# Linear attention and ternary feed-forward block: the key bias leaves TensorE, key tiles run earlier, and two tiles of the second feed-forward product are cut in halves

## The edit

In the prologue the bias stays on TensorE. From half 0 on, it is no longer a matmul. VectorE adds the bias while it takes the keys out of PSUM (`key_rows`). ScalarE makes two relus and an exp of them from SBUF (`exp_keys`), and GpSimd adds the two parts (`make_k`), where VectorE took a maximum before. All four key/value tiles are projected ahead of the output projection; the last `feed_2` tile of half h-2 moves behind it, and the second query projection moves behind the turns of the gelu rows. The state sums of key tiles 2 and 3 move from before `feed_1` to after its second tile. `feed_2` tiles 1 and 2 of half h-1 run as four half tiles after `feed_1` tiles 2, 3, 5 and 7, where they ran whole after tiles 1 and 3. The k-v product `make_kv` moves from before `feed_1` to VectorE's work of `feed_1` tile 3. The exp of the second query chunk gets a place of its own in `attn`, so `make_z` waits only for the first one. The bias rows are loaded a second time, spread over all partitions (`bk_all`).

```diff
-        exp_q = z[:].rearrange("p t e -> p (t e)").rearrange("p (c s) -> p c s", c=EC)
+
+        def exp_q(h, c):
+
+            rows = z[:, 2:4] if h.n < 2 and c == 1 else attn[:, 0:2] if c == 1 else z[:, 0:2]
+            return rows.rearrange("p t e -> p (t e)")
+
...
                 rows.then_inc(x_bo_made, 1)
 
+            def make_k(h, t):
+
+                pool.wait_ge(exp_k_made, h.at(NT, t + 1))
+                pool.tensor_tensor(k_sb[:, t], exp_k[:, t % 2], k_sb[:, t], ALU.add).then_inc(k_made, 1)
+
             pool.wait_ge(rows_loaded, 48)
             rows_plus_bo(Half(0))
...
 
             def half(h):
+                if h.n < NH - 2:
+                    make_k(h.ahead(2), 0)
+                    make_k(h.ahead(2), 1)
+                    make_k(h.ahead(2), 2)
                 power1(h)
+                if h.n < NH - 2:
+                    make_k(h.ahead(2), 3)
                 pool.wait_ge(r1_made, h.at(4, 4))
                 if h.n >= 1:
...
@@ -554,17 +573,20 @@
                     if first and w is wkv_lo:
                         pe.wait_ge(w_lo_made, 2)
                     for ec in range(EC):
-                        pe.matmul(M[bank][:], xt[:, ec, t * P:t * P + P], w[:, ec], start=(k == 0), stop=False)
+                        mm = pe.matmul(M[bank][:], xt[:, ec, t * P:t * P + P], w[:, ec], start=(k == 0),
+                                       stop=(not bias and k == 3 * EC - 1))
                         k += 1
                 if first:
                     pe.wait_ge(prep, PREP_BK)
-                pe.matmul(M[bank][:, 0:E], ones_r[:], bk_parts[:], start=False, stop=True).then_inc(m_filled, 1)
-
-            def sum_state(h, kv_drained, tiles=range(NT)):
+                if bias:
+                    mm = pe.matmul(M[bank][:, 0:E], ones_r[:], bk_parts[:], start=False, stop=True)
+                mm.then_inc(m_filled, 1)
+
+            def sum_state(h, keys_made, count, tiles=range(NT)):
 
                 if h.par == 0 and h.n >= 2 and 0 in tiles:
                     pe.wait_ge(kv_made, (h.n // 2) * 2 * EC + 2 * EC * h.lap)
-                pe.wait_ge(m_drained, kv_drained)
+                pe.wait_ge(keys_made, count)
                 for t in tiles:
                     for c in range(EC):
                         first = h.par == 0 and t == 0
...
-                    feed_2(h.ahead(-2), NT - 1, mu)
+                if near:
+                    project_kv(1, mu)
                 attend(h, 2, tu)
                 attend(h, 3, tu)
                 attn_drained = tu.first + tu.k
                 if near:
-                    project_kv(1, mu)
-                    first_keys_drained = mu.first + mu.k
+                    project_kv(2, mu)
                 pe.wait_ge(t_drained, attn_drained)
                 for c in range(EC):
                     turn(tu, [(t, attn[:, t, c * P:c * P + P]) for t in range(NT)])
                 a_turned = tu.first + tu.k
                 if near:
-                    project_q(h.ahead(2), 1, fu)
+                    project_kv(3, mu)
                 if late:
                     turn_gelu(h.ahead(-1), 1, 0, tu)
                 pe.wait_ge(t_drained, a_turned)
                 if h.n == 0:
                     pe.wait_ge(w_lo_made, 3)
                 project_o(tu)
+                if h.n >= 2:
+                    feed_2(h.ahead(-2), NT - 1, mu)
                 if late:
                     for t in range(1, NT):
                         turn_gelu(h.ahead(-1), 1, t, tu)
                 if near:
-                    for t in range(2, NT):
-                        project_kv(t, mu)
-                    kv_drained = mu.first + mu.k
+                    project_q(h.ahead(2), 1, fu)
                 if h.n == 0:
                     w2_times_rows(tu)
                 if near:
-                    sum_state(h.ahead(2), first_keys_drained, range(0, 2))
+                    sum_state(h.ahead(2), k_made, h.at(NT, 2), range(0, 2))
                 h_turned = turn_z(h, tu)
                 if late:
                     feed_2(h.ahead(-1), 0, mu)
-                if near:
-                    sum_state(h.ahead(2), kv_drained, range(2, NT))
                 pe.wait_ge(t_drained, h_turned)
                 for j in range(HC):
                     feed_1(h, j, fu)
-                    if late and j in FEED_2_AFTER:
-                        feed_2(h.ahead(-1), 1 + FEED_2_AFTER.index(j), mu)
+                    if near and j == 1:
+                        sum_state(h.ahead(2), k_made, h.at(NT, NT), range(2, NT))
                     if h.n == 0 and j == 1:
                         spread_rows(tu)
                     if j >= 4:
                         turn_gelu(h, 0, j - 4, tu)
+                    if late and j in FEED_2_AFTER:
+                        t, part = divmod(FEED_2_AFTER.index(j), 2)
+                        chunks = range(part * HC // 2, (part + 1) * HC // 2)
+                        rows = feed_2_chunks(h.ahead(-1), t + 1, mu, chunks, rows if part else None)
 
             half(Half(0))
             half(Half(1))
...
-                act.activation(exp_q[:, c], F[bank][:], ACT.Relu, scale=-1.0,
+                act.activation(exp_q(h, c), F[bank][:], ACT.Relu, scale=-1.0,
                                bias=minus_bq[:, c:c + 1]).then_inc(relu_q_made, 1)
                 act.wait_ge(relu_q_made, h.at(EC, c + 1))
-                act.activation(exp_q[:, c], exp_q[:, c], ACT.Exp, scale=-1.0).then_inc(exp_q_made, 1)
-
-            def keys_values(h, t, mu):
+                act.activation(exp_q(h, c), exp_q(h, c), ACT.Exp, scale=-1.0).then_inc(exp_q_made, 1)
+
+            def take_values(h, t, mu):
                 u, bank = mu.take()
                 act.wait_ge(m_filled, u + 1)
                 act.activation(v_sb[:, t, :, 0:P], M[bank][:, E:2 * E].rearrange("p (c m) -> p c m", c=EC),
-                               ACT.Identity)
+                               ACT.Identity).then_inc(v_taken, 1)
+                return u
+
+            def exp_keys(h, t, u):
+
+                act.wait_ge(m_drained, u + 1)
+                after(act, k_made, h.ahead(-2).at(NT, t - 1))
+                act.activation(exp_k[:, t % 2], k_sb[:, t], ACT.Relu, scale=-1.0).then_inc(relu_k_made, 1)
+                act.wait_ge(relu_k_made, h.at(NT, t + 1))
+                act.activation(k_sb[:, t], k_sb[:, t], ACT.Relu)
+                act.activation(exp_k[:, t % 2], exp_k[:, t % 2], ACT.Exp, scale=-1.0).then_inc(exp_k_made, 1)
+
+            def keys_values(h, t, mu):
+
+                u = take_values(h, t, mu)
                 after(act, m_drained, u - 1)
...
-                    keys_values(h.ahead(2), 0, mu)
-                if h.n >= 2:
-                    mu.take()
+                    u = take_values(h.ahead(2), 0, mu)
+                    exp_keys(h.ahead(2), 0, u)
+                    values_1 = take_values(h.ahead(2), 1, mu)
+                    values_2 = take_values(h.ahead(2), 2, mu)
                 hi_parts(a_hi_made, at_hi, tu)
                 for t in range(OT + NT * late + (h.n == 0)):
                     tu.take()
                 if near:
-                    keys_values(h.ahead(2), 1, mu)
+                    values_3 = take_values(h.ahead(2), 3, mu)
+                    exp_keys(h.ahead(2), 1, values_1)
+                    exp_keys(h.ahead(2), 2, values_2)
+                    exp_keys(h.ahead(2), 3, values_3)
                     exps_q(h.ahead(2), 1, fu)
-                    keys_values(h.ahead(2), 2, mu)
-                    keys_values(h.ahead(2), 3, mu)
                 hi_parts(h_hi_made, ht_hi, tu, scale="g1")
                 if h.n < NH - 3:
...
                 dve.tensor_tensor(k_sb[:, t], exp_k[:, t % 2], M[bank][:, 0:E], ALU.max).then_inc(m_drained, 1)
+
+            def key_rows(h, t, mu):
+
+                _, bank = mu.take()
+                dve.wait_ge(v_taken, h.at(NT, t + 1))
+                dve.tensor_tensor(k_sb[:, t], M[bank][:, 0:E], bk_all[:], ALU.add).then_inc(m_drained, 1)
 
             def carry_wait():
...
             def make_z(h):
                 if h.n < NH - 2:
-                    dve.wait_ge(q_made, h.ahead(2).at(EC, EC))
+                    dve.wait_ge(q_made, h.ahead(2).at(EC, 1))
                 dve.wait_ge(r1_made, h.at(4, 1))
...
                 if near:
-                    make_k(h.ahead(2), 0, mu)
-                if h.n >= 2:
-                    make_y2(h.ahead(-2), NT - 1, mu)
+                    key_rows(h.ahead(2), 0, mu)
                 make_attn(h, tu, 2)
                 if near:
+                    key_rows(h.ahead(2), 1, mu)
                     make_q(h.ahead(2), 0, fu)
+                    key_rows(h.ahead(2), 2, mu)
                 lo_parts(a_hi_made, h.at(EC), at_hi, at_lo, tu)
                 if near:
-                    make_k(h.ahead(2), 1, mu)
+                    key_rows(h.ahead(2), 3, mu)
                 if late:
                     gelu_stats(1, 0, tu)
```

(58 more changed lines are left out.)

## What the kernel has to compute

```python
q = elu(x @ Wq.T + bq) + 1
k = elu(x @ Wk.T + bk) + 1
v = x @ Wv.T + bv
KV = sum over s of k[s] (outer) v[s]                   # per batch and head
attn = (q @ KV) / (q . (sum over s of k[s]) + 1e-6)
x = layernorm(x + attn @ Wo.T + bo)                    # no gain, no shift
h = layernorm(x) * g1 + c1
h = gelu(h @ ternary(w1).T + b1)                       # 256 -> 1024, exact gelu
h = layernorm(h) * g2 + c2
x = layernorm(x + h @ ternary(w2).T + b2)              # 1024 -> 256
```

## Where the time went without the edit

| | us |
|---|---|
| median of 3 runs (lowest, highest) | 612.71 (611.9, 616.58) |
| the profiled execution: its own time | 616.27 |
| its span in the trace | 614.6 |
| TensorE matmul busy in the span | 595.6 (97%) |
| VectorE busy | 523.9 (85%) |
| ScalarE busy | 385.5 (63%) |
| GpSimd busy | 385.4 (63%) |
| 323.1 to 359.1, one half with h even: TensorE, VectorE busy | 36.00, 30.44 |
| 359.1 to 395.0, one half with h odd: TensorE, VectorE busy | 35.90, 33.13 |

### Profiler output for the unedited kernel

One profiled execution on the slowest core, in us unless ns is written; L12 is line 12 of the kernel. 1 busy time (PEld: TensorE's weight loads), 2 busy tenths in 40 slices (PEclk: granted clock), 3 DMA queues, 4 the chain that ended last, 5 costly groups with the idle time before them and its releaser, 6 DMA issues.

```text
span 614.6 us, 12199 instructions
## 1 busy us (share of the span) xinstructions
PE 595.6 (97%) x3898; PEld 530.6 (86%) x3898; DVE 523.9 (85%) x1342; ACT 385.5 (63%) x660; POOL 385.4 (63%) x553
## 2 busy tenths in 40 slices
PE   8899999999999999999999999999999999999995
PEld 6687688998989899898989989898998989997785
DVE  6857787879998789988898799987899978888997
ACT  6616947577684757768475776847667684724661
POOL 1404318369394866939486693957669295798483
PEclk9969999999999999999999999999999999999999
DMA  8401111010302010030201102020110101000002
GB/s 313 151 9 36 35 34 36 1 36 2 103 1 102 0 68 34 0 102 0 102 0 68 34 0 102 0 102 0 68 34 1 70 2 69 1 35 2 34 2 104
DMA packets 8673, 29.09 MB, mean 47 GB/s; under 512 B 1090, under 2 KB 1732, under 8 KB 8388
## 3 DMA queue, kind: packets, MB, share of 16 engines
q1 hardware_dynamic: 8352, 28.45, 13.1%
q10 hardware_dynamic: 292, 0.28, 0.2%
HBM read 20.33 MB, written 8.39 MB: 47 GB/s over the span
## 4 chain that ended last, share of the span: by engine, by line
PE 85%; DVE 8%; ACT 2%; issue 1%; POOL 1%; DMA 1%; SPq 0%; POOLq 0%; DVEq 0%
PE F L622 17%; PE M L643 17%; PE M L557 14%; PE T L519 11%; PE T L598 7%; PE F L543 6%; PE state L572 5%; PE T L586 4%; PE T L530 2%; DVE g_lo L1164 2%; PE M L561 1%; DVE st L1083 1%; DMA xt_raw<-in_x_turned 1%; DVE y L1141 1%; PE T L697 1%
## 5 line engine op out<-in xcount | busy, mean ns | idle before, releaser
L1164 DVE SCALAR_TENSOR_TENSOR g_lo<-g,vec,g_hi 128x512 fp32r<-128x512 f32 x128 | 113.8, 892 | 21.2 <-ACT g_hi L887 20.4
L882 ACT ACTIVATE g<-F,b_all,step 128x512 f32<-128x512 f32 x128 | 99.6, 778 | 51.4 <-PE F L622 51.0
L643 PE MATMUL M<-w_t,g_hi 128*128 128x256 f32 x496 | 124.8, 289 | 1.1 <-DVE g_lo L1164 0.6
L643 PE MATMUL M<-w_t,g_lo 128*128 128x256 f32 x496 | 121.5, 281 | 0.0
L622 PE MATMUL F<-at_hi,w_t 128*128 128x512 f32 x240 | 100.2, 418 | 1.4 <-DVE at_lo L1022 0.9
L643 PEld LDWEIGHTS M<-w_t,g_hi 128*128 128x128 f32 x496 | 93.3, 188 | 3.4 <-DVE g_lo L1164 1.0
L440 POOL TENSOR_TENSOR r<-var,minus_half 128x4 f32<-128x4 f32 x16 | 16.8, 1047 | 126.5 <-DVE var L1117 126.5
L622 PE MATMUL F<-at_lo,w_t 128*128 128x512 f32 x240 | 95.0, 396 | 0.0
L643 PEld LDWEIGHTS M<-w_t,g_lo 128*128 128x128 f32 x496 | 93.6, 189 | 1.2
L887 ACT ACTIVATE g_hi<-g,vec 128x512 fp32r<-128x512 f32 x128 | 89.8, 714 | 0.0
L1083 DVE BATCH_NORM_STATS2 st<-T 128x6 f32<-128x512 f32 x128 | 86.9, 685 | 1.1 <-PE T L519 1.1
(11 more groups left out here) (190 smaller groups left out, 1469.9 us busy)
## 6 DMA issues: line engine op xcount, KB each, us to landing
x_bo<-in_x SPq DMA_DIRECT2D x16, 512.0 KB, 3.3
xt_raw<-in_x_turned SPq DMA_DIRECT2D x15, 512.0 KB, 3.7
out<-y SPq DMA_DIRECT2D x15, 512.0 KB, 2.9
g<-in_w SPq DMA_DIRECT2D x2, 1024.0 KB, 8.9
xt_raw<-in_x_turned SPq DMA_DIRECT2D x2, 256.0 KB, 3.7
attn<-in_wkv SPq DMA_DIRECT2D x1, 512.0 KB, 5.1
y<-in_wq ACTq DMA_DIRECT2D x1, 256.0 KB, 3.7
y<-in_wo SPq DMA_DIRECT2D x1, 256.0 KB, 9.2
```

The source lines that it names most:

```text
L643: mm = pe.matmul(rows[:, 0:E], part[:, h.par, j, t * P:t * P + P], w2_t[:, j], start=(j == 0 and part is g_hi), stop=(j == HC - 1 and part ...
L882: act.activation(g[:, j], F[bank][:], ACT.Gelu, scale=step[:, 0:1], bias=b1_all[:, j:j + 1]).then_inc(gelu_made, 1)
L1164: dve.scalar_tensor_tensor(g_lo[:, h.par, j], g[:, j], vcol("g2", j), f32(g_hi[:, h.par, j]), ALU.mult, ALU.subtract).then_inc(g_lo_made, 1)
```

## Expected

The prediction took TensorE to bound the steady part, its chain of waits running there without a gap. It summed 612.7 - 6.7 (bias matmuls) + 5 (feed_1 waits) + 3 to 4 (make_kv) = about 614 us, range 606.5 to 622.

## Measured

The kernel now needs 3.9% more time.

The changed kernel takes 636.33 us (median of 5 runs, 636.02 to 639.44) where the kernel before takes 612.71. The ratio is 1.0386, with a 95% interval of 1.0358 to 1.0415: slower by 3.9%, or 23.6 us. The prediction was 614 us, with a range from 606.5 to 622.

What follows compares the result with a forecast made beforehand.

Steps and rivals of the forecast that it cites:

- The bias matmuls are worth 56 x 0.12 = 6.7 us: On TensorE's chain, the key tiles' bias matmuls over 14 halves: removing them was to save 6.7 us.
- The added work on ScalarE and GpSimd costs little: Two extra relus and adds on ScalarE and GpSimd, both 63% busy: little cost, no term in the sum.
- `feed_1` loses its cover, 0.3 to 0.5 us per half, 4 to 7 us in all: Before feed_1 in every half: TensorE waits for the turned rows' low parts, 4 to 7 us in all, 5 in the sum.
- `make_kv` in the loop makes TensorE wait up to 1.3 us in odd halves, 3 to 4 us in all: Second key tile, 7 odd halves: its bank comes late from VectorE's longer list, up to 1.3 us each, 3 to 4 summed.
- a shorter list elsewhere may take some of it: In odd halves, a shorter list elsewhere might absorb some of TensorE's wait of up to 1.3 us; 4 us put in.
- Cutting `feed_2` in halves changes no matmul: feed_2 tiles run as half tiles among feed_1's tiles: no matmul changes, so no term in the sum.

## Looking back

### Why the prediction was wrong: 23.6 us slower, not level

The main cause is that the new order uncovered waits for VectorE, and little of it lies in the extra key work. The changed kernel takes 636.3 us. With the state sums of key tiles 2 and 3 put back ahead of `feed_1` it took 629.8; with `make_kv` alone put back ahead of the `feed_1` loop 629.1; with both 621.8; with these two and `feed_2` in whole tiles again 611.6, against 612.0 for the kernel before beside it. The last kernel keeps the bias on VectorE, the early key tiles, and the relus, exps and adds on ScalarE and GpSimd. Three placements therefore carry about 25 us.

The runs can be lined up as one sum from the kernel before to the changed one: 3.5 us less for the missing bias matmuls, 2.4 more for everything else that the kernel with the three placements back has, 10.2 for the half tiles, 7.2 for the late state sums and 7.3 for the late `make_kv`, together 23.6. (The 3.5 and the 2.4 are rough to some tenths, as the two kernels were measured beside runs of the kernel before of 612.7 and 612.0 us.) In another order the shares differ, as the parts act on each other. The prediction had -6.7, nothing, nothing, 5 and 3 to 4. Two of its steps failed most: the half tiles at nothing, and the price of `make_kv` in the loop.

- **The bias matmuls are worth 56 x 0.12 = 6.7 us: mis-sized.** With nothing but these matmuls taken out of the kernel before, it took 609.2 us against 612.7, so 3.5 us. Each did hold TensorE for 0.12 us, but the turn of the attention rows behind key tile 1 could start no sooner than VectorE had finished them. Without the matmul, the weight loads of that turn waited 5.1 us in all for the attention rows, where they had waited 0.7.
- **The added work on ScalarE and GpSimd costs little: it held.** With it in place and the three placements back, the kernel took 611.6 us, 2.4 us over the kernel that only dropped the bias. Most of this lies at the start. The first projection behind the prologue's key tiles starts at 18.4 us instead of 16.4, and a pair of halves takes 71.50 us, next to 71.37 with the bias merely dropped. The second load of the bias rows, spread over all partitions, goes out among the first loads. The key and value weights took 6.6 to 7.2 us to land in the six kernels that have this load, and 5.0 and 5.1 in the two without it. That the load is the reason was not tried alone.
- **`feed_1` loses its cover, 0.3 to 0.5 us per half, 4 to 7 us in all: right in kind, the stall too small.** It was 0.7 to 0.8 us in odd and even halves. The query projection that now comes late starts a chain of relu, exp, `make_q`, statistics and low parts on two other engines. `feed_1` can start only 4.5 us after TensorE has gone on to the next item (355.95 to 360.41), and TensorE has 3.7 us of work to set against it (state sums, turns of z, one `feed_2` tile). My estimate took that chain too short. By the time of the kernel the place of the sums was worth 6.5 us alone and 7.2 with `make_kv` back, the upper end of the 4 to 7, since in odd halves the gain ran into the next wait. That the total came near is partly luck.
- **`make_kv` in the loop makes TensorE wait up to 1.3 us in odd halves, 3 to 4 us in all: this failed, in the wait it looked at and in size.** Behind VectorE's list TensorE stood 2.4 us per odd half, 17 us in seven if all are alike. I followed the list only to its end, where the second key tile waits for an M bank (0.8 us). I missed that the gelu statistics just behind `make_kv` free a T bank that TensorE wants for the turn after the last `feed_1` tile: 1.6 us. The turn that they read had been made by 329.8 us; they stood behind `make_kv`, from 332.67 to 335.07, in VectorE's list. The Trainium skill, "PSUM — Partial Sum Buffer", section "Engine vs sequencer instructions", says that the queues of VectorE, ScalarE and GpSimd are strictly first in, first out; the trace agrees, with the statistics starting at 335.07, as `make_kv` ends. I also discounted the 1.3 us with "a shorter list elsewhere may take some of it", though the list was longer: 15.8 us, against 12.5 before. Not all of the 2.4 us is the price of `make_kv`: moved back ahead of the loop, with nothing else changed, it gave 7.3 us, twice the forecast, and the wait for the last y2 grew from 2.9 to 5.4 us in its place.
- **Cutting `feed_2` in halves changes no matmul, so it was put at nothing: true of the matmuls, and the largest term that the sum lacked.** Its last y2 moved to the very end of VectorE's list, and it left `feed_1` tiles 0 to 2 with no filler but the state sums. With the other two parts back, the half tiles cost 621.8 - 611.6 = 10.2 us. With the other two parts left as the change has them, undoing the half tiles gained nothing (639.5 us against 636.3). The price was not in the matmuls but in when the other engines get and give back their banks.

What stays open: how much of those 10.2 us belongs to the place of the last y2 and how much to the missing filler for the gelu. In the 621.8 us kernel the weight loads waited 6.8 us for either, where they had waited 0 and 1.6 us in the kernel before. The two were not tried apart.

### What to carry to other kernels

When one engine is busy without a gap, nearly everything in its list is cover for somebody's latency. Before moving a piece, write down for each wait behind it how much work stood in between and how much the waiting chain needs, and do this for every bank that the other engine's list frees, not only for the one at its end. An engine at 85% on average can have next to no slack in every second stage: here VectorE was busy 33.1 of 35.9 us in odd halves, and an item of 2.4 us moved from a place where it filled an idle wait into a dense list cost 1.0 us of the kernel's time in each of them (7.3 us in all). A part of such a reordering can't be judged alone: the same half tiles cost 10 us in one setting and nothing in another.

### What was not expected of the hardware

The same VectorE instruction, g_lo (it reads two tiles in SBUF and writes one), has no fixed price. Its mean over 128 was 892 ns in the kernel before, 945 ns in the changed one, and 994 ns in the kernel with sums and `make_kv` put back. There its first three after the y2 took 3.26 us, while GpSimd was working on mean_rows and x_e:

```profile
316.71 3.26 DVE L1210 SCALAR_TENSOR_TENSOR g_lo<-g,vec,g_hi 128x512 fp32r<-128x512 f32 x3
```

With the whole tiles back as well the mean was 888 ns, with the same key work on GpSimd. So the amount of GpSimd's work does not set it; what runs beside it may. In the changed kernel's trace, the 7 single g_lo that met nothing on GpSimd took 0.73 to 0.75 us, and the 19 that met its additions to x_bo took 1.14 to 1.31 (GpSimd's spans are rough). One of the 19, and what ran beside it:

```profile
331.51 1.24 DVE L1210 SCALAR_TENSOR_TENSOR g_lo<-g,vec,g_hi 128x512 fp32r<-128x512 f32 x1
...
330.47 4.32 POOL L392 TENSOR_TENSOR x_bo<-x_bo,bo_all 128x256 f32<-128x256 f32 x4
```

The Trainium skill, "SBUF — State Buffer", section "Who interferes with whom", states that a VectorE instruction with two SBUF inputs contends with a GpSimd instruction that reads SBUF. The trace fits this, as the additions to x_bo read two tiles in SBUF; no run isolated it.

A stall costs more than the idle column of the trace shows: `feed_1` of the changed kernel has 0.54 us of idle time ahead of it in an odd half, and this is a stall of 0.7 us by the starts of the instructions.
